# Projection and output pieces between attention steps, each cut into two halves in consecutive steps

## The edit

Each `qk`, `v` and `cond` piece of the loop is cut in two. The first half is issued in the piece's step and the second half in the step after it: for `qk` the first and second half of the contraction, for `v` the first and second tile of 128 rows, for `cond` the skip part and the attention part. The semaphore that hands the bank to VectorE is raised by the second half, and VectorE's emptying moves one place later in its own order. The other pieces stay whole, in their steps. The matmuls, their shapes and their number are the same.

```diff
--- before.py
+++ after.py
@@ -101,6 +101,15 @@
                 80: ("cond", 0, 0), 82: ("cond", 0, 1), 88: ("cond", 1, 0), 90: ("cond", 1, 1), 93: ("ffn", 0),
                 96: ("cond", 2, 0), 98: ("cond", 2, 1), 101: ("ffn", 1), 104: ("cond", 3, 0), 106: ("cond", 3, 1), 109: ("ffn", 2),
                 111: ("ffn", 3), 114: ("cond", 4, 0), 115: ("cond", 4, 1), 118: ("cond", 5, 0), 120: ("cond", 5, 1), 122: ("ffn", 4)}
+
+    TWO_STEPS = ("qk", "v", "cond")
+    halves_at = {}
+    for g, name in sorted(spare_at.items()):
+        if name[0] in TWO_STEPS:
+            halves_at.setdefault(g, []).append((name, 0))
+            halves_at.setdefault(g + 1, []).append((name, 1))
+        else:
+            halves_at.setdefault(g, []).append((name, 1))
     fills = [name for g, name in sorted(spare_at.items()) if not (name[0] == "cond" and name[2] == 0)]
     spare = {name: n for n, name in enumerate(fills)}
     for u in range(U):
@@ -875,8 +884,9 @@
                     begin_group(*group_at[g + LAG])
                 if g < 0:
                     continue
-                if g in spare_at and not (spare_at[g][0] == "cond" and spare_at[g][2] == 0):
-                    empty_spare(spare_at[g])
+                for name, part in halves_at.get(g, []):
+                    if part == 1 and not (name[0] == "cond" and name[2] == 0):
+                        empty_spare(name)
                 if g % KT == KT - 1:
                     normalise(g // KT)
                 if g == 0:
@@ -922,11 +932,11 @@
                     ins = nc.tensor.transpose(bank[:, t * P:(t + 1) * P], src[:, half * KT // 2 + t, kc * P:(kc + 1) * P], ident[:])
                 return ins
 
-            def project_qk(bank, r, m, half):
+            def project_qk(bank, r, m, half, kcs=(0, 1)):
 
                 b, c = divmod(r, C)
                 at = b * S + half * BANK
-                for kc in range(C):
+                for kc in kcs:
                     ins = nc.tensor.matmul(bank, wqk_T[:, m, kc, c * P:(c + 1) * P], xn_T[:, kc, at:at + BANK],
                                            start=(kc == 0), stop=(kc == C - 1))
                 return ins
@@ -940,9 +950,9 @@
                                                squares[:, m, half * BANK:(half + 1) * BANK], start=True, stop=True)
                 return ins
 
-            def project_v(bank, b, i):
-
-                for t in range(2):
+            def project_v(bank, b, i, ts=(0, 1)):
+
+                for t in ts:
                     at = b * S + (2 * i + t) * P
                     for kc in range(C):
                         ins = nc.tensor.matmul(bank[:, t * H:(t + 1) * H], xn_T[:, kc, at:at + P], wv_T[:, kc, :],
@@ -1013,16 +1023,17 @@
             for name in order:
                 early_job(name)
 
-            def spare_job(name):
+            def spare_job(name, part):
 
                 kind, n = name[0], spare[name]
                 bank = ps[:, SPARE, :]
-                if n == 0:
+                first = part == 0 or kind not in TWO_STEPS
+                if n == 0 and first:
                     wait_evacuated(pe, holder[SPARE])
-                elif not (kind == "cond" and name[2] == 1):
+                elif first and not (kind == "cond" and name[2] == 1):
                     pe.wait_ge(spare_free, n)
                 if kind == "qk":
-                    ins = project_qk(bank, *name[1:])
+                    ins = project_qk(bank, *name[1:], kcs=(part,))
                 elif kind == "xT":
                     _, b, kc, half = name
                     pe.wait_ge(normed, b * KT + (half + 1) * KT // 2)
@@ -1033,20 +1044,21 @@
                 elif kind == "wT":
                     ins = turn_weight(bank, vwu_raw[:, name[1] - 2, :, :])
                 elif kind == "v":
-                    ins = project_v(bank, name[1], name[2])
+                    ins = project_v(bank, name[1], name[2], ts=(part,))
                 elif kind == "skip":
                     ins = skip_weights(bank, name[1])
                 elif kind == "ffnT":
                     pe.wait_ge(ffn_quantised, 1)
                     ins = turn_weight(bank, ffn_tmp[:, 3, :].rearrange("p (c i) -> p c i", c=C))
                 elif kind == "cond":
-                    ins = cond_rows(bank[:, name[2] * H:(name[2] + 1) * H], name[1], name[2])
+                    ins = cond_rows(bank[:, name[2] * H:(name[2] + 1) * H], name[1], name[2], skip=part == 0, attention=part == 1)
                     if name[2] == 0:
                         return
                 elif kind == "ffn":
                     pe.wait_ge(turned[name[1] % 2], 16 * (name[1] // 2 + 1))
                     ins = ffn_rows(bank, name[1])
-                ins.then_inc(spare_full, 1)
+                if part == 1:
+                    ins.then_inc(spare_full, 1)
 
             general = {}
 
@@ -1126,8 +1138,8 @@
                     scores(g + LAG)
                 if g < 0:
                     continue
-                if g in spare_at:
-                    spare_job(spare_at[g])
+                for name, part in halves_at.get(g, []):
+                    spare_job(name, part)
                 weighted_v(g)
 
             for i, u in enumerate(AFTER):
```

## The program it belongs to

```python
s1, s2 = styles[:, :H], styles[:, H:]
x_n = layernorm(x * s1[:, None, :])
q = heads(einsum('bsh,oh->bso', x_n, q_weight) * q_dc)      # dc: rsqrt(sum(w^2 s^2) + 1e-8)
k = heads(einsum('bsh,oh->bso', x_n, k_weight) * k_dc)
v_flat = einsum('bsh,oh->bso', x_n, v_weight) * v_dc * s2
attn = softmax(einsum('bhqd,bhkd->bhqk', q, k) * d ** -0.5)
out = einsum('bhqk,bhkd->bhqd', attn, heads(v_flat))
cond = einsum('bsh,oh->bso', out, w_weight) * w_dc + einsum('bsh,oh->bso', v_flat, u_weight) * u_dc
result = x + einsum('bsd,od->bso', mxfp4(cond, delta_act), mxfp4(weight, delta_w)) + bias
```

## Where the time went without the edit

| | |
|---|---|
| median of 3 runs | 376.59 us (375.24 to 377.79) |
| profiled execution, its own time | 378.48 us |
| its span | 376.8 us, granted clock 0.954 |
| TensorE matmuls busy | 330.9 us (88%) |
| ScalarE busy | 258.7 us (69%), the exponentials 239.5 us |
| VectorE busy | 184.4 us (49%) |
| TensorE busy from 285 to 345 us | 59.82 of 60 us |
| TensorE waits for ScalarE's exponentials, in all | 0.6 us |
| chain of waits: TensorE, VectorE | 66%, 15% |

### Profiler output for the unedited kernel

One profiled execution on the slowest core, in us unless ns is written; L12 is line 12 of the kernel. 1 busy time (PEld: TensorE's weight loads), 2 busy tenths in 40 slices (PEclk: granted clock), 3 DMA queues, 4 the chain that ended last, 5 costly groups with the idle time before them and its releaser, 6 DMA issues.

```text
span 376.8 us, 5294 instructions
## 1 busy us (share of the span) xinstructions
PE 330.9 (88%) x1984; PEld 130.1 (35%) x1984; DVE 184.4 (49%) x477; ACT 258.7 (69%) x294; POOL 52.8 (14%) x50
## 2 busy tenths in 40 slices
PE   0569379999999799969999699999999999999943
PEld 0435222232333222324432222433343433443532
DVE  1885790675454235680416236354444444346394
ACT  2526268787999648947788478879787888687300
POOL 1540100017000022004000022002030201022020
PEclk9998858999999989978999899999999999999998
DMA  7701881404404400282006200530055102000002
GB/s 220 240 0 33 196 196 26 150 18 122 105 3 116 109 0 2 59 178 101 2 0 168 59 0 0 141 86 16 1 141 126 47 0 71 0 15 30 16 1 84
DMA packets 15541, 27.10 MB, mean 72 GB/s; under 512 B 7696, under 2 KB 9360, under 8 KB 15120
## 3 DMA queue, kind: packets, MB, share of 16 engines
q1 hardware_dynamic: 15504, 26.63, 27.4%
HBM read 6.96 MB, written 2.10 MB: 24 GB/s over the span
## 4 chain that ended last, share of the span: by engine, by line
PE 66%; DVE 15%; SPq 8%; DMA 5%; ACT 3%; issue 2%; DVEq 0%; ACTq 0%
PE ps L1118 28%; PE ps L1100 18%; SPq L331 7%; PE ps L930 6%; PE ps L966 4%; PE ps L970 3%; DMA k_stack<-parts 3%; ACT probs L583 2%; PE ps L979 2%; DMA probs<-in_x_dram 2%; PE ps L948 2%; DVE pv_scaled L795 1%; PE ps L922 1%; DVE probs L646 1%; PE ps L956 1%
## 5 line engine op out<-in xcount | busy, mean ns | idle before, releaser
L583 ACT ACTIVATE probs<-ps 128x1024 f32<-128x1024 f32 x256 | 239.5, 1042 | 70.5 <-PE ps L1100 70.0
L1118 PE MATMUL ps<-probs,v_cur 128*32 128x512 f32 x1024 | 139.6, 619 | 3.5 <-DVE pv_T L785 3.2
L1100 PE MATMUL ps<-q_stack,k_stack 64*128 64x512 f32 x512 | 98.1, 460 | 8.4 <-DMA k_stack<-parts 7.9
L1100 PEld LDWEIGHTS ps<-q_stack,k_stack 64*128 64x128 f32 x512 | 40.9, 191 | 119.8 <-ACT probs L583 97.6
L930 PE MATMUL ps<-xn_T,wqk_T 128*128 128x512 f32 x64 | 38.0, 731 | 9.6 <-DVE parts L680 6.3
L1118 PEld LDWEIGHTS ps<-probs,v_cur 128*32 128x32 f32 x1024 | 20.6, 109 | 54.2 <-issue 41.8
L785 DVE STREAM_TRANSPOSE pv_T<-ps 128x512 f32<-128x512 f32 x16 | 11.5, 716 | 51.4 <-PE ps L1118 51.4
L795 DVE TENSOR_TENSOR pv_scaled<-pv_T,pv_inverse 32x256 f32<-32x256 f32 x64 | 28.8, 449 | 1.2
L839 DVE TENSOR_SCALAR parts<-ps,demod 128x512 fp32r<-128x512 f32 x12 | 8.8, 737 | 35.9 <-PE ps L930 25.4
L467 POOL TENSOR_TENSOR squares<-parts 128x1024 bf16<-128x1024 f32 x6 | 11.4, 1895 | 92.3 <-DVE parts L839 92.3
L478 POOL TENSOR_TENSOR late<-ffn_tmp 128x512 f32<-128x512 f32 x7 | 8.9, 1275 | 100.1 <-DVE ffn_tmp L727 100.1
(11 more groups left out here) (117 smaller groups left out, 216.9 us busy)
## 6 DMA issues: line engine op xcount, KB each, us to landing
q_stack<-parts SPq DMA_DIRECT2D x64, 128.0 KB, 2.7
k_stack<-parts SPq DMA_DIRECT2D x64, 128.0 KB, 2.8
x_res<-in_x_dram SPq DMA_DIRECT2D x3, 1024.0 KB, 8.0
out_dram<-late SPq DMA_DIRECT2D x8, 256.0 KB, 2.7
probs<-in_x_dram SPq DMA_DIRECT2D x2, 512.0 KB, 6.9
styles<-in_cond_dram SPq DMA_DIRECT2D x2, 256.0 KB, 5.9
late<-demod_dram SPq DMA_DIRECT2D x1, 512.0 KB, 4.1
probs<-in_L_cond_q_weight_dram SPq DMA_DIRECT2D x1, 256.0 KB, 6.5
```

The costliest lines, as they stand in the source:

```text
L583: nc.scalar.activation(probs[:, at:at + 2 * BANK], ps[:, bank:bank + 2, :].rearrange("p a n -> p (a n)"), ACT.Exp, scale=SCALE).then_inc(e ...
L1100: ins = nc.tensor.matmul(ps[:, 2 * (i % S_BUFS) + tile, :], k_stack[rows, a, h, kt * P:(kt + 1) * P], q_stack[rows, a, h, qh * BANK:(qh + ...
L1118: ins = nc.tensor.matmul(ps[j * HEAD_W:(j + 1) * HEAD_W, PV_BANK, :], v_cur[:, a, kt, j, :], probs[:, at:at + BANK], start=(kt == 0), stop ...
```

## A guess before measuring

The prediction took TensorE itself to bound the loop of steps. It summed 376.6 + 5.6 - 0.4 + 1.0 + 0.8 + 0.3 = 383.9 us and predicted 383.5 us, range 378.5 to 386.5.

## On the chip

New time over old: 1.0335, so slower.

The kernel after takes 388.44 us (median of 4, 386.41 to 389.79), before 376.1 us (median of 4, 375.24 to 377.79): a ratio of 1.0335, 95% interval 1.0287 to 1.0382, about 12.3 us slower. The forecast was 383.5 us, with 386.5 us as its upper end.

A forecast was written before the change was run, and what follows sets the result against it.

The forecast's parts named there:

- That TensorE bounds the loop and smoothing gains nothing: Loop of steps: TensorE busy 59.8 of 60 us, waiting only 0.6 us for ScalarE over the run, so spreading gains nothing.
- 0.20 us for each split, 5.6 us in all: Pieces between steps: entering and leaving a piece costs 0.20 us, paid again by a half; 28 x 0.20 = 5.6 us.
- 0.96 us at step 48: After a value piece, at 165.30: TensorE's 3.05 us wait for VectorE grows by about 0.96 us, with half the piece ahead.
- 0.8 us at step 122: Last condition bank: its second half comes one step later, so TensorE should wait about 0.8 us for VectorE to read it.
- 0.4 us hidden in the waits for the stacks: Waits before 130.43 (2.80 us) and near 212, for the stacks' DMAs: they hide perhaps 0.4 us of the added boundaries.
- 0.3 us for shorter gaps between query and key pieces: Two-step gaps between query/key pieces get one step shorter, which may add 0.3 us.
- The list of new waits: TensorE's waits: they change little; terms -0.4, +1.0, +0.8 and +0.3 us, and no others.
- a way to 375.5 us: Whole loop: the 0.20 us overlaps with neighbours' filling and ScalarE is smoothed a little; about 375.5 us; within 1% had chance 0.18.

## Review

### Why the prediction was wrong

**Main cause.** The change adds no matmul but costs 12.3 us (388.44 against 376.1 us). About 5.0 us of it is for more changes between full-array matmuls and the small tiles of the attention step, 0.20 us for each of 25 of the 28 split pieces. About 5.1 us is in waits of TensorE, because work is handed over a step later on four paths without slack. The rest is in part the clock, about 1.7 us by an estimate. With 24 of the pieces split, those whose later hand-over makes no new wait, the kernel took 5.2 us more than before. With only the other four split, those of steps 13, 48, 106 and 120, it took 6.4 us more: four pieces cost about as much as the other 24. With each piece left whole but issued one step later, so that no boundary is added, the kernel took 9.7 us more, and all four waits are in its trace.

**That TensorE bounds the loop and smoothing gains nothing: right.** It was busy for 59.8 of 60 us in a stretch of the loop before, and no run became faster by spreading the work.

**0.20 us for each split, 5.6 us in all: right in size, 0.6 us less in effect.** It was read before the change from one piece, 1.92 us long with records of 0.43 us in it. Afterwards the two halves took 1.06 and 1.05 us. The first three splits were hidden: TensorE waits at step 13 for VectorE, which comes from a layer norm at the same time in both traces (the piece starts at 83.63 in both, after a wait of 0.62 us before and 1.28 us after). That leaves 25 x 0.20 = 5.0 us. The Trainium skill, page "TensorEngine Tiling (Array Packing)", section "Key Properties", says that changing the tiling mode drains TensorE. By that rule each additional change costs something, and the 0.20 us agrees, though no run tells the drain apart from the other costs of a group's start.

**0.96 us at step 48, 0.8 us at step 122: right.** The forecast was that TensorE's wait for VectorE at step 48 grows, since only half of the value piece now stands ahead of it, and that the feed-forward piece of step 122 has to wait for its bank. They measured 0.87 and 0.82 us.

**0.4 us hidden in the waits for the stacks, 0.3 us for shorter gaps between query and key pieces: wrong, small.** The first are two waits of about 3 us that end with DMAs that lay out queries and keys for the scores. They changed by -0.05 and +0.17 us; their end moved with TensorE. Of the second the trace shows nothing.

**The list of new waits was the step that failed.** The forecast held that waits change little, and named the ones where TensorE already waited or where two pieces stand two steps apart. It put two others at nothing, without following the paths on which something was just in time. Together they measured 3.4 us; with them the forecast's own sum of 383.9 us comes to 387.3 us, above its upper end of 386.5 us.

- Step 111, 1.6 us. The rows of the attention layer's output of step 106 go through VectorE, GpSimd and a transposing DMA to the feed-forward piece of step 111. Before, the piece started 2.59 us after the DMA's issue and waited for nothing; after, it started 2.55 us after the issue and had waited 1.56 us. A step takes TensorE 1.65 us, so its lateness came through almost whole.
- Step 19, 1.8 us. The late piece of step 13 moved GpSimd's addition of the bias by 1.85 us, and VectorE's product, which runs beside it, was held until the addition's end: 3.82 us for an instruction that takes 0.41 us when the addition is elsewhere. With the addition moved about 30 us later in the changed kernel, the four products of this place took 1.70 instead of 5.43 us, the wait was gone and the kernel took 385.1 us instead of 388.4 us. Beside the moved addition another product took 4.38 us, where nothing waited for it. The Trainium skill, page "SBUF — State Buffer", section "SBUF: two separate sides", says that a VectorE instruction with two SBUF inputs and a GpSimd instruction that reads SBUF need one shared port pair, which the one that starts first holds for its whole instruction. The trace agrees: the product has two SBUF inputs, starts second and ends just behind the addition, 93.20 against 92.93 before and 95.05 against 94.76 after.

**The clock was left out.** Behind the 2.0 us wait of step 19 two of three profiled executions that have it ran TensorE at 1.2 GHz for a while (0.86 granted from 92 to 104 us, about 1.7 us); the three without the wait did not. The profiled execution of the changed kernel escaped it, and had besides no slow stretch at 130 us as the one of the kernel before had (a piece of 1.92 us took 3.60 us there, 1.7 us more), so the two traces differ by only 7.9 us.

**The sum again with measured terms:** 376.1 + 5.0 boundaries + 1.8 + 0.9 + 1.6 + 0.8 + 0.1 of waits = 386.3 us, and 388.0 us with 1.7 us of clock. Measured were 388.4 us. How often an execution pays the clock stays open, so that term is an estimate from two profiles.

The forecast also named a way to 375.5 us: the boundary overlaps with its neighbours, and ScalarE's work is smoothed. The 24 splits that made no new wait refute it, as they cost 5.2 us (ratio 1.0143, 1.0085 to 1.0201).

### What to carry to other kernels

Here TensorE was busy without a gap, so cutting its side work finer bought nothing and paid each change of shape again; the price could be read beforehand as a piece's length less the records inside it. A list of waits shows only the paths that are already late: before a hand-over is delayed, follow each of its consumers, also through GpSimd and a DMA, and compare its arrival with its use. And ask what a delayed job on GpSimd will then run beside.

### What the runs showed of the hardware

- A VectorE product of two SBUF operands, 0.41 us alone, took 2.17, 3.82 and 4.38 us beside a GpSimd addition of 4.5 to 4.6 us, and ended 0.27 to 0.29 us after it.
- Behind a wait of 2.0 us, with TensorE busy without a gap for over 10 us ahead of it, TensorE ran at 1.2 GHz in two of three profiles; weighted sums of 1.06 us took 1.94 us there. In the third it stayed at 2.4 GHz.
- One more group of full-array matmuls between two groups of small tiles cost 0.20 us: 1.92 us for a whole piece, 1.06 and 1.05 us for its halves.
